# Masked attention layers: maxima products placed apart, projections in two halves, and another owner of the bias seed

### What is the reference?

```
xn = layernorm(x)
q, k, v = heads(xn @ Wq + bq), heads(ctx @ Wk + bk), heads(ctx @ Wv + bv)   # 16 heads of depth 16
scores  = q @ k.T / 4                      # 512 x 512 per head
scores  = where(mask, -big, scores)        # layers 0 and 3; layer 1 also adds adj[S, S]
x       = x + (softmax(scores) @ v) @ Wo + bo
```

### Which lines change?

- In each position the first maxima unit goes ahead of the score half and the second behind it (before: both ahead).
- The shared products (transposes, projections, output) are cut into two halves of 256 columns or two 128-token tiles, one on either side of the second unit; the transposition of the maxima stays whole, ahead of it.
- Layers 0 and 3: ScalarE seeds only half 0; TensorE adds the bias in half 1 of every step. Layer 1: ScalarE seeds both halves of every step, and VectorE's addition is gone.
- Some shared products stand at other positions (VALUES, FRONT, TAIL).

```diff
         def by_act(s, half):
-            return half == 0 or s % 2 == 1
-
-        def by_dve(s, half):
-            return adj is not None and not by_act(s, half)
-
-        def by_pe(s, half):
-            return adj is None and not by_act(s, half)
+            return adj is not None or half == 0
...
-        VALUES = [(1, "v", 0), (5, "v", 1)]
-        FRONT = [(12, "xT", 0), (15, "xT", 1), (18, "k", 0), (20, "k", 1), (25, "q", 0), (28, "q", 1)]
-        TAIL = [(8, "out", 0), (10, "out", 1)]
+        VALUES = [(0, "v", 0), (4, "v", 1)]
+        FRONT = [(14, "xT", 0), (16, "xT", 1), (20, "k", 0), (22, "k", 1), (24, "q", 0), (28, "q", 1)]
+        TAIL = [(8, "out", 0), (12, "out", 1)]
...
+        def pe_shared(pe, n, kind, i, base, b, piece):
+            if piece == 0 and later(base + n):
                 pe.wait_ge(front_read, base + n)
+            cols = slice(piece * D, (piece + 1) * D)
...
             elif kind in "qk":
...
                 for c in range(DC):
-                    last = nc.tensor.matmul(front_ps[:, :], wt[:, c, i * P:(i + 1) * P], src[:, c, :],
+                    last = nc.tensor.matmul(front_ps[:, cols], wt[:, c, i * P:(i + 1) * P], src[:, c, cols],
                                             start=c == 0, stop=c == DC - 1)
...
+            if piece == 1:
+                last.then_inc(front_full, 1)
...
                 if has(b, a):
-                    for i in pair:
-                        unit = (b * STEPS + a) * GH + i
-                        if later(unit - 1):
-                            pe.wait_ge(maxed, unit - 1)
-                        nc.tensor.matmul(p1_ps[i % 2][:, :], ...).then_inc(p1_done, 1)
+                    pe_max_unit(pe, b, a, a_par, 2 * half)
                 if has(b, s):
+                    pe_scores(pe, b, s, half, par)
+                for n, kind, i in here:
+                    pe_shared(pe, n, kind, i, uses_before(b), b, 0)
+                for n, kind, i in shared(plan, p):
+                    if kind == "m":
+                        pe_maxima(pe, n, i, uses_before(b), b)
+                if has(b, a):
+                    pe_max_unit(pe, b, a, a_par, 2 * half + 1)
+                for n, kind, i in here:
+                    pe_shared(pe, n, kind, i, uses_before(b), b, 1)
                 if half == 1 and has(b, s - 1):
+                    pe_values(pe, b, s, par)
-                for n, kind, i in shared(plan, p):
-                    pe_shared(pe, n, kind, i, uses_before(b), b, par)
...
# VectorE, in dve_positions
-                if has(b, s) and by_dve(s, half):
...
-                    turned = biasT[:, s % TPB:s % TPB + 1, :].to_broadcast([P, 2, S])
-                    nc.vector.tensor_tensor(probs[:, s % 2 * 2 + half, :, :], p2_ps[half][:, :, :], turned, ALU.add).then_inc(biased, 1)
```

More of the change, by code:

```diff
@@ L146, in masked_attention @@
         p2_done = sem("p2_done")
-        biased = sem("biased")
         exp_done = sem("exp_done")
@@ L173, in masked_attention @@
         START = 7
-        END = 12
+        END = 14
         def plan_of(b):
@@ L214, in group_split @@
             return j if has(b, j * TPB) else None
-        def counted(kind, b, s, half):
-            return b * sum(kind(*u) for u in HALVES_OF) + sum(kind(*u) for u in HALVES_OF[:s * 2 + half + 1])
         def seeds(b, s, half):
[L221 to L228, removed]
+            return b * sum(by_act(*u) for u in HALVES_OF) + sum(by_act(*u) for u in HALVES_OF[:s * 2 + half + 1])
+        def pe_shared(pe, n, kind, i, base, b, piece):
+            if piece == 0 and later(base + n):
                 pe.wait_ge(front_read, base + n)
+            cols = slice(piece * D, (piece + 1) * D)
             if kind == "xT":
-                if i == 0:
+                if i == 0 and piece == 0:
                     pe.wait_ge(xn_ready, b + 3)
-                for t in range(TPB):
+                for t in (2 * piece, 2 * piece + 1):
                     last = nc.tensor.transpose(front_ps[:, t * P:(t + 1) * P],
@@ L236, in pe_shared @@
             elif kind in "qk":
-                if kind == "k" and i == 0:
+                if kind == "k" and i == 0 and piece == 0:
                     pe.wait_ge(ctx_in, (b + 3) * 16)
@@ L240, in pe_shared @@
                 for c in range(DC):
-                    last = nc.tensor.matmul(front_ps[:, :], wt[:, c, i * P:(i + 1) * P], src[:, c, :],
+                    last = nc.tensor.matmul(front_ps[:, cols], wt[:, c, i * P:(i + 1) * P], src[:, c, cols],
                                             start=c == 0, stop=c == DC - 1)
             elif kind == "v":
[L244 to L254, removed]
+                t = 2 * i + piece
@@ L255, in pe_shared @@
+                for c in range(DC):
+                    last = nc.tensor.matmul(front_ps[:, cols], ctxT[:, c, t * P:(t + 1) * P],
+                                            wv_sb[:, c, :], start=c == 0, stop=c == DC - 1)
             else:
-                if i == 0:
+                if i == 0 and piece == 0:
                     pe.wait_ge(heads_ready, b * DC)
[L258 to L262, removed]
@@ L263, in pe_shared, with pe_maxima @@
-            last.then_inc(front_full, 1)
+                t = 2 * i + piece
+                for c in range(DC):
+                    last = nc.tensor.matmul(front_ps[:, cols], heads_outT[:, c, t * P:(t + 1) * P],
+                                            wo_sb[:, c, :], start=c == 0, stop=c == DC - 1)
+            if piece == 1:
+                last.then_inc(front_full, 1)
+        def pe_maxima(pe, n, j, base, b):
+            pe.wait_ge(front_read, base + n)
+            pe.wait_ge(m_split, b * NG + j + 1)
+            for t in range(TPB):
+                last = nc.tensor.matmul(front_ps[0:GH * 3, t * P:(t + 1) * P],
+                                        m_parts[:, t, :, :].rearrange("p h k -> p (h k)"), ident_bf[:, :],
+                                        start=True, stop=True)
+            last.then_inc(front_full, 1)
@@ new lines, in pe_max_unit, with pe_scores @@
+        def pe_max_unit(pe, b, a, a_par, i):
+            unit = (b * STEPS + a) * GH + i
+            _, _, j, t = ahead(a - LEAD)
+            if later(unit - 1):
+                pe.wait_ge(maxed, unit - 1)
+            nc.tensor.matmul(p1_ps[i % 2][:, :], q_stack[0:KS, a_par, j * GH + i, t * P:(t + 1) * P],
+                             k_stack[0:KS, a_par, j * GH + i, :], start=True, stop=True).then_inc(p1_done, 1)
+        def pe_scores(pe, b, s, half, par):
+            j, kb = s // TPB, s % TPB
+            pair = (2 * half, 2 * half + 1)
+            if half == 0 and kb == 0:
+                pe.wait_ge(m_placed[j % 2], (b * (NG // 2) + j // 2 + 1) * GH * 16)
+            if every_mask and s < TPB and not by_act(s, half):
+                pe.wait_ge(bias_ready, b * MK + TPB + kb + 1)
+            if by_act(s, half):
+                pe.wait_ge(seeded, seeds(b, s, half))
+            elif later(b * STEPS + s):
+                pe.wait_ge(exp_done, b * HALVES + 2 * s + half - 1)
+            for i in pair:
+                last = nc.tensor.matmul(p2_ps[half][:, i % 2, :], k_stack[:, par, j * GH + i, kb * P:(kb + 1) * P],
+                                        q_stack[:, par, j * GH + i, :], start=not by_act(s, half), stop=by_act(s, half),
+                                        skip_group_check=by_act(s, half))
+            if not by_act(s, half):
+                for i in pair:
+                    last = nc.tensor.matmul(p2_ps[half][:, i % 2, :], ident_bf[:, :], biasT[:, kb, :],
+                                            start=False, stop=True)
+            last.then_inc(p2_done, 1)
@@ new lines, in pe_values @@
+        def pe_values(pe, b, s, par):
+            j, kb = (s - 1) % STEPS // TPB, (s - 1) % TPB
+            v_par = par if s else 1 - par
+            pe.wait_ge(exp_done, b * HALVES + 2 * s)
+            if kb == 0 and later(b * NG + (s - 1) // TPB):
+                pe.wait_ge(oT_read, b * NG + (s - 1) // TPB)
+            for i in range(GH):
+                nc.tensor.matmul(oT_ps[CW * i:CW * i + HD + 1, :], v_aug[:, v_par, kb, j * GH + i, :],
+                                 probs[:, (s - 1) % 2 * 2 + i // 2, i % 2, :],
+                                 start=kb == 0, stop=kb == TPB - 1).then_inc(pv_done, 1)
@@ L268, in pe_positions @@
                 s, half = p // 2, p % 2
-                pair = (2 * half, 2 * half + 1)
                 a, over, j, t = ahead(s)
-                if has(b, a):
[L272 to L275, removed]
-                    for i in pair:
-                        unit = (b * STEPS + a) * GH + i
-                        if later(unit - 1):
-                            pe.wait_ge(maxed, unit - 1)
-                        nc.tensor.matmul(p1_ps[i % 2][:, :], q_stack[0:KS, a_par, j * GH + i, t * P:(t + 1) * P],
-                                         k_stack[0:KS, a_par, j * GH + i, :], start=True, stop=True).then_inc(p1_done, 1)
```

(20 more changed lines are left out.)

### Where does the old version spend its time?

The page is one execution under the profiler, slowest core; times in us unless marked ns, Lnnn a source line. Parts: engine busy times, 40 slices in busy tenths (PEclk is TensorE's granted clock), DMA queues, the critical chain, the costliest instruction groups (busy, mean ns, idle before and its releaser), DMA issues. The chain is left out here.

```text
span 3937.3 us, 66613 instructions
## 1 busy us (share of the span) xinstructions
PE 3204.4 (81%) x16721; PEld 1523.3 (39%) x16721; DVE 2542.3 (65%) x7732; ACT 2278.4 (58%) x3034; POOL 1118.4 (28%) x1194
## 2 busy tenths in 40 slices
PE   5888888799578888876997888888379889866897
PEld 2333332344222322224653555555123333225565
DVE  4776776677578788755215777888867777745531
ACT  1887879444177677762114666676538888861111
POOL 3344431000444455401112432331332211101232
PEclk8999999899799999977998999998589999985899
DMA  5322330000343333301007988997031221103242
GB/s 143 82 66 69 84 76 18 22 1 0 100 108 96 89 92 89 84 9 48 0 15 245 305 286 278 312 325 262 24 79 39 49 66 41 34 12 107 69 101 67
DMA packets 212154, 392.83 MB, mean 100 GB/s; under 512 B 24633, under 2 KB 76986, under 8 KB 211658
## 3 DMA queue, kind: packets, MB, share of 16 engines
q1 hardware_dynamic: 168777, 296.38, 27.1%
q10 hardware_dynamic: 36864, 83.90, 5.7%
q0 software_dynamic: 6144, 8.39, 1.3%
HBM read 189.88 MB, written 96.47 MB: 73 GB/s over the span
## 5 line engine op out<-in xcount | busy, mean ns | idle before, releaser
L452 DVE CUSTOM_DVE_ANT_0 A_sums<-A_p_ps,A_bias 128x512 bf16<-128x512 f32 x1536 | 1003.9, 685 | 366.1 <-PE A_p_ps L280 348.8
L535 ACT ACTIVATE A_probs<-A_p_ps 128x1024 f32<-128x1024 f32 x704 | 715.0, 1017 | 191.5 <-PE A_p_ps L293 152.5
L280 PE MATMUL A_p_ps<-A_k_stack,A_q_stack 96*128 96x512 bf16 x1536 | 538.0, 396 | 231.1 <-DVE A_nmax L452 221.9
L512 ACT ACTIVATE A_p_ps<-A_biasT 128x1024 f32<-128x1024 bf16 (+1 forms) x576 | 592.0, 1028 | 73.7 <-ACT A_probs L535 2.9
L293 PE MATMUL A_p_ps<-A_q_stack,A_k_stack 99*128 99x512 bf16 x1536 | 473.6, 391 | 41.2 <-ACT A_p_ps L512 39.2
L308 PE MATMUL A_oT_ps<-A_probs,A_v_aug 128*17 128x512 f32 x3072 | 422.3, 623 | 0.5 <-ACT A_probs L535 0.5
L280 PEld LDWEIGHTS A_p_ps<-A_k_stack,A_q_stack 96*128 96x128 bf16 x1536 | 131.6, 98 | 723.6 <-DVE A_nmax L452 626.0
L1107 DVE CUSTOM_DVE_ANT_0 A_scores<-A_qk_ps,A_rel_in 128x384 f32<-128x384 f32 (+3 forms) x512 | 232.6, 486 | 83.3 <-PE A_qk_ps L991 72.0
L1014 PE MATMUL A_t_ps<-ident,A_scores 128*128 128x128 f32 x1280 | 226.5, 298 | 57.2 <-DVE A_probsT L1097 47.4
L1097 DVE COPY A_probsT<-A_t_ps 128x384 f32<-128x384 f32 (+3 forms) x512 | 229.0, 484 | 54.3 <-PE A_t_ps L1014 45.6
L1162 ACT ACTIVATE A_rel_out<-A_rel_ps 128x1024 f32<-128x1024 f32 (+3 forms) x256 | 180.1, 704 | 141.7 <-PE A_rel_ps L980 132.6
(11 more groups left out here) (345 smaller groups left out, 5407.5 us busy)
## 6 DMA issues: line engine op xcount, KB each, us to landing
A_k_stack<-A_parts SPq DMA_DIRECT2D x192, 256.0 KB, 5.0
A_q_stack<-A_parts SPq DMA_DIRECT2D x192, 256.0 KB, 5.2
A_rel_dram<-A_rel_out ACTq DMA_DIRECT2D x64, 512.0 KB, 5.1
A_rel_in<-A_rel_dram SPq DMA_DIRECT2D x64, 512.0 KB, 5.0
A_rel_dram<-A_rel_out ACTq DMA_DIRECT2D x64, 384.0 KB, 4.1
A_rel_in<-A_rel_dram SPq DMA_DIRECT2D x64, 384.0 KB, 5.2
A_ctxT<-in_ctxT SPq DMA_DIRECT2D x32, 512.0 KB, 6.3
A_mask_in<-in_mask SPq DMA_DIRECT2D x64, 256.0 KB, 4.4
```

What stands on the lines that cost most here:

```text
L280: nc.tensor.matmul(p1_ps[i % 2][:, :], q_stack[0:KS, a_par, j * GH + i, t * P:(t + 1) * P], k_stack[0:KS, a_par, j * GH + i, :], start=Tru ...
L452: nc.vector.tensor_tensor_reduce(out=sums[:, i % NX, :], in0=p1_ps[i % 2][:, :], in1=bias[:, t, :], scale=-1.0, scalar=3.4028235e38, op0=A ...
L512: nc.scalar.activation(p2_ps[half][:, :, :], turned, ACT.Copy).then_inc(seeded, 1)
L535: nc.scalar.activation(dst, src, ACT.Exp).then_inc(exp_done, 1)
```

### What were the times without the change?

| | |
|---|---|
| median, us | 3940.72 |
| profiled execution: time / span, us | 3939.15 / 3937.3 |
| granted TensorE clock, mean | 0.912 |
| busy PE / PEld, us | 3204.4 (81%) / 1523.3 (39%) |
| busy DVE, us | 2542.3 (65%) |
| busy ACT, us | 2278.4 (58%) |
| busy POOL, us | 1118.4 (28%) |
| mean DMA rate, GB/s | 100 |

### What was expected?

No engine is full in the masked layers; TensorE and VectorE wait for each other because of work order. Layer 1's 56 us plus the outer layers' 10, less edges, gave 3940.7 - 61 = about 3880 us, range 3825 to 3940.

### Faster or slower?

Change in run time: -2.3%.

The changed kernel takes 3848.7 us (median of 4 runs, 3844.61 to 3850.41) against 3938.4 us before: a ratio of 0.977, 95% interval 0.975 to 0.979, or 90 us less.

The account below looks back on a forecast made before the run.

Parts of the forecast that it names:

- The mutual wait of TensorE and VectorE: Masked layers: each waits for the other through work order; in layer 0 VectorE idles 46.9 us of 250, TensorE 22.5.
- Outer layers: recover 5 us a batch, pay some 4 us for TensorE's extra products, 10 us in all: Layers 0 and 3: reordering recovers 5 of TensorE's 9.9 us idle (layer 0), added pairs cost 4; 10 us taken.
- Halved projections as part of the recovery: Layers 0 and 3: spread products and halved projections together recover 5 us a batch; halves also load weights twice.
- Layer 1: 7 us a batch, 56 us: Layer 1: VectorE loses 9.8 us of additions a batch, ScalarE gains 8.2 of seeds; batch falls from 86.2 to 79.
- the room read from TensorE's idle time: Layer 1: TensorE idle 16.2 us a batch, ScalarE rising to about 72, leaving room for a 79 us batch.
- The way to the slower side: Outer layers pay TensorE's 5.1 us a batch on top (82 us), layer 1 gives only 30: 3992 us; slower chance 0.09.
- 5 us off the gain: Whole kernel: a little taken off for edges, from a summed gain of 66 us to 61.

### Why the forecast total nearly held and its split did not

**What moved the time.** In layers 0 and 3 the cause is the order of TensorE's work: 53.8 us net, with the second maxima unit of a position (one head's product, whose row maximum VectorE takes) behind the score half and the shared products at new positions. Measured over the new owners of the seeds alone (630.1 and 621.2 us; the owner is the engine that brings the mask into a score half), the first takes 28.7 and 30.1 us off, the second with the unit pair kept together 30.5 and 34.0 us, both 50.7 and 42.8 us. In layer 1 it is the owner of the seed: VectorE's additions are gone, which alone is worth 25.5 of the 28.1 us. The two parts need each other. The new order with the old owners made the kernel 29 us slower (3965.4 us): layer 0 had nearly its whole gain, layer 3 had 8.6 of its 19.7 us, and layer 1 lasted 731.9 us for 667.7. The new owners in the old order left the total as it was (3935.6 us), and together they take 90 us off.

**The mutual wait of TensorE and VectorE, as what bounds the outer layers: right for TensorE, not for VectorE.** TensorE's wait for VectorE's buffers fell from 63.2 to 34.2 us in layer 0 and from 64.2 to 34.7 in layer 3; the layers fell by 34.1 and 19.7. VectorE's wait for units, which the forecast held against the old order, hardly moved in layer 0 (122.2 and 118.6 us). What went there is VectorE's own wait for the values projection, 43.5 us in 14 waits before and none after, which no step of the forecast had. With the units apart at the old positions it was 29.2 us, with the unit pair kept together at the new ones 15.0.

**Outer layers: recover 5 us a batch, pay some 4 us for TensorE's extra products, 10 us in all: the wrong size, and the step that failed is the price.** The change of owners alone made these layers 16.6 and 23.1 us longer, 2.1 and 2.9 us a batch over 8 batches and not 4. The order then took 50.7 and 42.8 us off, 6.3 and 5.4 us a batch. The net is 4.3 and 2.5 us a batch where 1 was forecast, or 53.8 us over both layers for 10. Counting the busy time of an added product as time added was the error: 64 pairs of matmuls of 0.63 us were put into each layer (40 us), and in the new order layer 0 takes 579.4 us with the new owners and 579.7 us with the old ones, layer 3 578.4 and 589.5 us. Split by TensorE's own time, the step that failed is the same: against the kernel before, its idle time fell by 34.5 and 28.4 us (4.3 and 3.5 us a batch, where 5 were forecast), while its busy time rose by only 0.4 and 8.7 us (0.1 and 1.1 us a batch, where 4 were).

**Halved projections as part of the recovery: wrong.** With the products uncut the kernel took 3845.5 us, and the outer layers 580.0 and 578.1 us for 579.4 and 578.4. What counted was where a product stands. The new positions of projections, transpositions and outputs are all first halves of a step, where no values product follows; before, four of the ten stood in second halves, and the trace shows a 1.05 us values product and a 1.98 us projection back to back with VectorE idle for 2.94 us. Moving them (with the maxima, whose place is worth under 3 us in the outer layers) is worth 21 and 13 us in layers 0 and 3. That it is this evenness and not another trait of the new positions was not tried by itself; VectorE's shorter wait for the values projection comes with the new positions as well.

**Layer 1: 7 us a batch, 56 us: half came.** VectorE's relief gave 25.5 us alone. Units apart gave 19.0 more (623.2 us with those two edits only, 44.5 under the kernel before). The rest of the change then gave 16.4 back, and that was not foreseen. The step that failed is the room read from TensorE's idle time: that time fell by 19.7 us with the whole change, 2.5 us a batch for the 7 forecast. The 16.4 us are not idle time: TensorE is idle 107.7 us of the layer with those two edits and 108.4 us with the whole change, but busy 515.5 and 531.2 us, at a granted clock of 0.96 and 0.93. From these rows, 515.5 us at 0.96 would be 532 us at 0.93 (an estimate), so the lower clock is of the size of the whole loss; it is not the only thing that moves the busy time, which was 531.8 us at 0.95 with the new owners alone. Halving is not the reason, since the layer lasts 639.9 us with the products uncut.

One part that was tried is the place of the transposed maxima. Ahead of the second unit TensorE meets the last step in which VectorE splits the maxima into bf16 parts, and its matmuls wait 27.3 us for it in this layer where they waited 2.4. With the maxima at the end of the position again, layer 1 lasts 628.5 us instead of 639.6, and the whole kernel 3833.0 us instead of 3848.7 (the intervals overlap). Of these 11.1 us, 9.5 are again busy time, at 0.94 for 0.93. What lowers the clock, and what the other 5 us of the loss are, stays open. The forecast looked at what the change adds to each engine, not at which product it puts ahead of which wait.

This is how one of these waits looks in the changed kernel, in layer 1. GpSimd starts a large addition, VectorE a small subtraction just behind it, and the small one ends with the large one:

```profile
1302.52 2.35 POOL L546 TENSOR_TENSOR x_sb<-x_sb,A_bo_bc 128x1024 f32 x1
1302.64 2.28 DVE L414 TENSOR_TENSOR A_m_parts<-A_m_rest,A_m_parts 128x16 bf16<-128x16 f32 x1
...
1304.97 0.59 PE L251 MATMUL A_front_ps<-ident_bf,A_m_parts 128*12 128x128 bf16 x4 [2.03 <-DVE A_m_parts L414]
...
1305.49 0.61 PE L261 MATMUL A_p_ps<-A_k_stack,A_q_stack 96*128 96x512 bf16 x1
```

The last line is a unit's product, which took 0.38 us shortly ahead of the wait. The windows around it (the granted clock is the third number from the end) show why: the clock fell from 1.00 to 0.50, its lower level of 1.2 GHz, at the start of this wait, behind shorter waits of 0.56, 0.23 and 0.65 us, and was back at 1.00, 2.4 GHz, by 1310 us. So this wait did not bring it down, but the work behind the wait ran at half the clock.

```profile
1302.60:1302.80 0.20, 0.20 (x2) 0.00 (x0) 0.17 (x2) 0.20 (x2) 0.20 (x1) 1.00 0.32 113
1303.00:1303.20 0.20, 0.00 (x0) 0.00 (x0) 0.20 (x1) 0.20 (x1) 0.20 (x1) 0.50 0.14 51
1306.00:1308.00 2.00, 2.00 (x10) 0.28 (x10) 0.70 (x2) 1.45 (x2) 0.00 (x0) 0.50 0.00 0
1310.00:1312.00 2.00, 2.00 (x11) 1.29 (x10) 1.14 (x3) 1.51 (x2) 0.00 (x0) 1.00 0.05 14
```

**The way to the slower side, TensorE's added work on top and layer 1 near ScalarE's limit: partly there.** The added work did show in the outer layers, 39.7 us for the 82 named, but only with the old order. ScalarE, busy 85% of a stretch in the middle of layer 1, was not full.

**The sum.** 3880 us were forecast and 3848.7 measured. The outer layers gave 44 us more than forecast and layer 1 gave 28 less; that these two errors have opposite signs and left 16 us is luck. Most of the rest of the 31 us lies outside the layers, where the forecast had taken 5 us off the gain and 8 us came: 6.1 behind the last unit and 1.8 ahead of the first. The 6.1 us go with the owners: the kernels with the new ones need 445.8 to 447.7 us from there to the end, those with the old ones 452.8 and 454.7, whether the loop of the last batch ends at position 12 or 14 (END, raised for the later output product and not in the cut diff).

### What carries over to other kernels?

Where two engines feed each other through two buffers, look for the longest run of the feeder without an item for the other one: spacing items out and keeping long products from following each other can pay for added work on the feeder. Price an added instruction in the order in which it will run, not by its busy time in the old one. A change of order and a change of owner can each be worth nothing or less and much together, so time them apart and together. A wait moved ahead of a unit is a wait moved onto the feeder (27.3 us for 2.4 here), though taking it away again gave only 1.6 us of the feeder's idle time back. And where two orders leave an engine equally idle, compare its busy time and its granted clock for the same work: in layer 1 the 16 us were there.

### What was not expected of the hardware?

A VectorE subtraction of 128x16 elements, 186 ns in the median, took up to 2276 ns in layer 1 of the changed kernel, beside a GpSimd addition of 2.35 us that had started 0.12 us before it. The Trainium skill, "SBUF — State Buffer", section "Who interferes with whom", says that a VectorE instruction with two inputs in SBUF contends with a GpSimd instruction that reads SBUF, and that contention between the two is an exclusive lock. The trace agrees: both inputs of the subtraction lie in SBUF, and it ends 0.05 us behind the addition. In the kernel before it took up to 2289 ns in this layer as well, but there TensorE's matmuls waited only 2.4 us in all for the split maxima.

TensorE's busy time did not count its work. Over layer 0 the kernel with the new owners alone is busy 559.45 us with 2695 matmul records:

```profile
53.40:683.50 630.10, 559.45 (x2695) 202.31 (x2695) 441.13 (x1360) 427.61 (x463) 236.84 (x190) 0.97 0.26 66
```

and the changed kernel with its products uncut, which has the same products in another order, 538.16 us with 2701 (the whole change, whose halved products count twice, 538.29 us with 2813):

```profile
53.00:633.00 580.00, 538.16 (x2701) 201.16 (x2704) 449.83 (x1361) 420.59 (x463) 236.26 (x190) 0.98 0.29 71
```

The Trainium skill, "Perfetto Trace Analysis", section "Identifying the Most-Contended Engine", warns that matmul busy time does not tell how near TensorE is to its limit, since matmuls are pipelined. The trace agrees: 21 us less busy time for the same products, of which the granted clock, 0.98 for 0.97, accounts for some 6 us (an estimate from these rows).
